# Order of weight loads and gate groups at the start, and halves in the last output block, of a linear-attention and spiking-FFN layer

## What was changed

The two halves of wg are issued right behind those of wv, without a statistic between them. The loads of chunks 4 to 7 of x wait for the first half of wg in place of the second half of wv, and the loads of chunks 8 to 11 no longer wait for wg. The gate groups of supertile 0 run directly behind its v groups, ahead of the transposes of chunks 4 to 7 and of the q groups of supertile 1; ScalarE and VectorE follow that order. Chunk 8 takes its statistics on VectorE as chunks 0 to 7 do. The last of the 64 output blocks, NL, is projected in two halves of 256 features into two banks, then counted, gated, summed and stored half by half, with the residual sum on VectorE; block 62 goes through the ordinary path, its `wom` ahead of its `pjs`.

```diff
+    NX0 = min(9, NCH)
+    NL, HW = NB - 1, FH // 2
+    def lbank(h):
+        return bank[(3 + NL % 3, 0)[h]]
+    def lhalf(ap, h):
+        return ap[:, h * HW:(h + 1) * HW]
...
-    GORDER = ([(0, kind, i) for kind in "qkv" for i in range(4)]
-              + [(0, "g", 0), (0, "g", 1)] + [(1, "q", i) for i in range(4)]
-              + [(0, "g", 2), (0, "g", 3)]
+    GORDER = ([(0, kind, i) for kind in KINDS for i in range(4)]
+              + [(1, "q", i) for i in range(4)]
...
-    GBANK0 = (0, 1, 2, 4, 5, 6, 7, 0, 1, 2, 4, 5, 6, 4, 0, 1, 2, 7, 5, 6)
+    GBANK0 = (0, 1, 2, 4, 5, 6, 7, 0, 1, 2, 4, 5, 6, 4, 5, 6, 0, 1, 2, 7)
...
 # TensorE
+        def pjl(h):
+            if h == 0:
+                e.wait_ge(v_ac, 5 * (NL - 3) + 5)
+            for ft in range(NFT):
+                m = e.matmul(lbank(h)[:, 0:HW], HF[:, ft * SW + 3 * CH:ft * SW + 4 * CH],
+                             pj[:, ft * D + FH + h * HW:ft * D + FH + (h + 1) * HW],
+                             start=ft == 0, stop=ft == NFT - 1)
+            m.then_inc(p_pl, 1)
...
             vgroup(0, i)
+        for i in range(4):
+            if i % 2 == 0:
+                e.wait_ge(d_wt["wg"][i // 2], 16)
+            bank_free(gnum(0, "g", i))
+            qkg(0, "g", i)
 
         xt(4)
...
             qkg(1, "q", j, 0, 2 * CH)
-        e.wait_ge(d_wt["wg"][0], 16)
-        for i in range(2):
-            bank_free(gnum(0, "g", i))
-            qkg(0, "g", i)
         xt(6)
...
             qkg(1, "q", j, 2 * CH, SW)
-        e.wait_ge(d_wt["wg"][1], 16)
-        for i in range(2, 4):
-            bank_free(gnum(0, "g", i))
-            qkg(0, "g", i)
...
-                for n in range(8 * s, min(8 * s + 8, NB - 2)):
+                for n in range(8 * s, min(8 * s + 8, NL)):
                     wom(n)
                     pjs(n)
-        for n in (NB - 2, NB - 1):
-            pjs(n)
-        for n in (NB - 2, NB - 1):
-            wom(n)
+        for h in range(2):
+            pjl(h)
+        wom(NL)
...
 # ScalarE
         vcopy(0, 1)
-        xnorm0(4)
         vcopy(0, 2)
...
         vcopy(0, 3)
-        for c in range(5, 8):
-            xnorm0(c)
         gate(0, 0)
+        xnorm0(4)
         gate(0, 1)
-        if NCH > 8:
-            lnsum(8)
-            lnsq(8)
-        for i in range(4):
-            phi(1, "q", i)
+        xnorm0(5)
         gate(0, 2)
+        xnorm0(6)
         gate(0, 3)
+        xnorm0(7)
+        phi(1, "q", 0)
+        phi(1, "q", 1)
+        if NX0 > 8:
+            xnorm0(8)
+        phi(1, "q", 2)
+        phi(1, "q", 3)
...
 # VectorE
-                if n < NB - 2:
-                    ot(n)
-        for k in range(5):
-            count(NB - 1, k)
-        ot(NB - 2)
-        gg(NB - 1)
-        ot(NB - 1)
...
+                ot(n)
+        e.wait_ge(d_out[NL % 3], 16 * (NL // 3))
+        e.wait_ge(d_xo[NL % 3], 16 * (NL // 3 + 1))
+        for h in range(2):
+            y, ac = lbank(h)[:, 0:HW], lhalf(AC[NL % 2], h)
+            e.tensor_scalar(out=ac, in0=y, scalar1=THS[0], scalar2=1.0, op0=ALU.is_gt,
+                            op1=ALU.mult)._wait_ge(p_pl, h + 1).then_inc(v_cl, 1)
+            for k in range(1, 5):
+                e.scalar_tensor_tensor(out=ac, in0=y, scalar=THS[k], in1=ac, op0=ALU.is_gt,
+                                       op1=ALU.add)._wait_ge(v_cl, 5 * h + k).then_inc(v_cl, 1)
+        e.wait_ge(p_wo, NB)
+        for h in range(2):
+            ac, gh, oh = [lhalf(b, h) for b in (AC[NL % 2], GG[NL % 2], OT[NL % 3])]
+            e.scalar_tensor_tensor(out=gh, in0=lhalf(TG[NL % 2], h), scalar=1.0, in1=ac,
+                                   op0=ALU.add, op1=ALU.mult
+                                   )._wait_ge(a_tl, h + 1).then_inc(v_gl, 1)
+            e.scalar_tensor_tensor(out=oh, in0=lhalf(bank[6 + NL % 2], h), scalar=0.1, in1=gh,
+                                   op0=ALU.mult, op1=ALU.mult
+                                   )._wait_ge(v_gl, h + 1).then_inc(v_ol, 1)
+            e.tensor_tensor(out=oh, in0=oh, in1=lhalf(XO[NL % 3], h), op=ALU.add
+                            )._wait_ge(v_ol, h + 1).then_inc(v_end, 1)
...
 # GpSimd
-        for i in range(2):
-            wload(wv, wv_d, i * 2048, (i + 1) * 2048, d_wt["wv"][i])
-        scale_bias(4)
-        scale_bias(5)
-        for i in range(2):
-            wload(wg, wg_d, i * 2048, (i + 1) * 2048, d_wt["wg"][i])
-        scale_bias(6)
-        scale_bias(7)
+        for name, buf, src in (("wv", wv, wv_d), ("wg", wg, wg_d)):
+            for i in range(2):
+                wload(buf, src, i * 2048, (i + 1) * 2048, d_wt[name][i])
+        for c in range(4, NX0):
+            scale_bias(c)
...
 # SyncE
-        e.wait_ge(d_wt["wv"][1], 16)
+        e.wait_ge(d_wt["wg"][0], 16)
         for c in range(4, 8):
             xload(c)
-        e.wait_ge(d_wt["wg"][1], 16)
         for c in range(8, min(12, NCH)):
             xload(c)
```

More of the change, by code:

```diff
@@ L169, in build_program @@
     g_ot = sem("g_ot")
+    p_pl, v_cl, a_tl, v_gl, v_ol, d_ol = [
+        sem(n) for n in ("p_pl", "v_cl", "a_tl", "v_gl", "v_ol", "d_ol")]
+    NL, HW = NB - 1, FH // 2
[3 more added lines that the diff above has]
+        return ap[:, h * HW:(h + 1) * HW]
     def tok(b, c, n):
@@ L221, in xn_ready @@
     def xn_ready(c):
-        return (a_xn0, c + 1) if c < 8 else (g_xn, c - 7)
+        return (a_xn0, c + 1) if c < NX0 else (g_xn, c - NX0 + 1)
     def fbank(f):
@@ L528, in lnsq @@
         def lnsq(c):
-            e.wait_ge(a_sum, c - 7)
-            e.wait_ge(g_mean, c - 7)
+            e.wait_ge(a_sum, c - NX0 + 1)
+            e.wait_ge(g_mean, c - NX0 + 1)
             st = STATS[c % 4]
@@ L644, in act_program @@
                 tanh(n)
-        tanh(NB - 1)
+        e.wait_ge(v_gg, NL - 1)
+        for h in range(2):
+            e.activation(lhalf(TG[NL % 2], h), lhalf(AC[NL % 2], h), AF.Tanh, scale=0.1
+                         )._wait_ge(v_cl, 5 * h + 5).then_inc(a_tl, 1)
     def dve_program(e):
@@ L793, in dve_program @@
                 phi(0, kind, i)
[L794 to L799, removed]
         e.wait_ge(a_tb, 21)
@@ L803, in dve_program @@
                         ).then_inc(v_su, 1)
-        xrcopy(6)
-        xrcopy(7)
+        for c in range(4, 8):
+            bn(c)
+        for c in range(4, 8):
+            xrcopy(c)
+        if NX0 > 8:
+            bn(8)
         for i in range(4):
@@ L880, in stats_mean @@
             e.tensor_scalar(out=st[:, 1:2], in0=st[:, 0:1], scalar1=-1.0 / D, scalar2=0.0,
-                            op0=ALU.mult, op1=ALU.add)._wait_ge(a_sum, c - 7
+                            op0=ALU.mult, op1=ALU.add)._wait_ge(a_sum, c - NX0 + 1
                                                                 ).then_inc(g_mean, 1)
@@ L886, in xnorm @@
             e.tensor_scalar(out=st[:, 3:4], in0=st[:, 2:3], scalar1=1.0 / D, scalar2=EPS_LN,
-                            op0=ALU.mult, op1=ALU.add)._wait_ge(a_sq, c - 7
+                            op0=ALU.mult, op1=ALU.add)._wait_ge(a_sq, c - NX0 + 1
                                                                 ).then_inc(g_var, 1)
             e.tensor_tensor(out=st[:, 4:5], in0=st[:, 3:4], in1=MHALF[:], op=ALU.pow
-                            )._wait_ge(g_var, c - 7).then_inc(g_rstd, 1)
+                            )._wait_ge(g_var, c - NX0 + 1).then_inc(g_rstd, 1)
             e.tensor_scalar(out=XN[c % 2][:], in0=XB[c % 4][:], scalar1=st[:, 1:2],
                             scalar2=st[:, 4:5], op0=ALU.add, op1=ALU.mult
-                            )._wait_ge(g_rstd, c - 7).then_inc(g_xn, 1)
+                            )._wait_ge(g_rstd, c - NX0 + 1).then_inc(g_xn, 1)
         def qgm(c):
@@ L929, in pool_program @@
             scale_bias(2 + i)
-        for i in range(2):
-            wload(wv, wv_d, i * 2048, (i + 1) * 2048, d_wt["wv"][i])
-        scale_bias(4)
-        scale_bias(5)
-        for i in range(2):
-            wload(wg, wg_d, i * 2048, (i + 1) * 2048, d_wt["wg"][i])
-        scale_bias(6)
-        scale_bias(7)
+        for name, buf, src in (("wv", wv, wv_d), ("wg", wg, wg_d)):
[3 more added lines that the diff above has]
+            scale_bias(c)
         e.wait_ge(a_tb, 21)
         qgm(0)
-        if NCH > 8:
-            stats_mean(8)
-            xnorm(8)
         npiece = 0
@@ L1024, in store @@
         def store(n):
[L1025 to L1028, removed]
+            e.wait_ge(g_ot, n + 1)
             e.dma_start(out=out_rows(n, out_d), in_=OT[n % 3][:]
@@ L1064, in sp_program @@
                 xrload(s + 1)
-            for n in range(8 * s, 8 * s + 8):
+            for n in range(8 * s, min(8 * s + 8, NL)):
                 store(n)
@@ L1070, in sp_program @@
                     yload(s + 1)
+        for h in range(2):
+            e.wait_ge(v_end, h + 1)
+            e.dma_start(out=lhalf(out_rows(NL, out_d), h), in_=lhalf(OT[NL % 3], h)
+                        ).then_inc(d_ol, 16)
         for i in range(3):
```

(3 more changed lines are left out.)

## The computation

```python
xn = layernorm(x)                                  # x: (8, 4096, 1024) float32
# attention: 8 heads of 64, phi(u) = elu(u) + 1
q, k, v = phi(xn @ W_Q.T), phi(xn @ W_K.T), xn @ W_V.T
S = g4 * S + outer(k_t, v_t); z = g3 * z + k_t     # recurrence over the tokens
out = (S . q_t) / (z . q_t + 1e-6)
y = (out * sigmoid(xn @ W_g_w.T + W_g_b)) @ W_O.T
# FFN with five spiking steps
h = square(relu(xn @ W_fc.T))                      # 1024 -> 4096
f = spike_count(h @ W_proj.T) / 5                  # 4096 -> 1024
x = x + y * silu(f)
```

## Baseline

| | before |
|---|---|
| median of the timed executions | 1264.46 us |
| the profiled execution's own time | 1265.25 us |
| its span (slowest core, core 4) | 1263.7 us |
| spans of the 8 cores | 1258.1 to 1263.7 us |
| TensorE matmul busy | 1221.7 us (97%) |
| VectorE busy | 700.3 us (55%) |
| ScalarE busy | 379.4 us (30%) |
| GpSimd busy | 220.6 us (17%) |
| share of TensorE in the chain that ended last | 93% |

### Its profile

How to read it: one execution, slowest core, us unless ns; L and a number is a source line. 1 busy time by engine, 2 the same in 40 slices (tenths; PEclk the granted TensorE clock), 3 DMA queues, 4 the chain that set the end, 5 groups by cost and what they waited for, 6 DMA issues and landing times.

```text
span 1263.7 us, 18381 instructions; the slowest of 8 cores (1258.1 to 1263.7 us)
## 1 busy us (share of the span) xinstructions
PE 1221.7 (97%) x6722; PEld 590.0 (47%) x6850; DVE 700.3 (55%) x1098; ACT 379.4 (30%) x642; POOL 220.6 (17%) x296
## 2 busy tenths in 40 slices
PE   5699999999999999999999999999999999999997
PEld 3355555555544444444444444444444444444443
DVE  4367777776736544654465355536544653565366
ACT  4666667654220131023103301320131023003200
POOL 2254554532201100110010011001100110110011
PEclk9899999999999999999999999999999999999999
DMA  9667767421881201210121012002201220211011
GB/s 164 199 155 179 166 165 177 125 80 29 139 175 51 84 17 43 74 52 17 67 68 50 24 61 84 17 34 67 67 17 50 68 66 1 67 67 50 1 51 58
DMA packets 40890, 98.86 MB, mean 78 GB/s; under 512 B 4321, under 2 KB 12642, under 8 KB 38754
## 3 DMA queue, kind: packets, MB, share of 16 engines
q1 hardware_dynamic: 34320, 75.64, 17.7%
q0 software_dynamic: 6336, 22.02, 11.3%
q10 hardware_dynamic: 146, 0.00, 0.0%
HBM read 90.31 MB, written 29.36 MB: 95 GB/s over the span
## 4 chain that ended last, share of the span: by engine, by line
PE 93%; DMA 2%; DVE 2%; issue 1%; ACT 1%; POOL 0%; SPq 0%; DVEq 0%; ACTq 0%
PE pb L352 35%; PE pb L333 35%; PE pb L250 11%; PE pb L371 4%; PE pb L263 4%; DMA wv_sb<-wv 1%; PE pb L237 1%; DMA XB<-x_tok 1%; DVE AT L683 1%; PE pb L299 1%; PE pb L310 1%; PE pb L278 1%; PE pb L270 1%; PE pb L317 1%; DVE K L678 0%
## 5 line engine op out<-in xcount | busy, mean ns | idle before, releaser
L352 PE MATMUL pb<-pj_sb,HF 128*128 128x512 bf16 x2007 | 449.3, 379 | 2.2
L333 PE MATMUL pb<-XRF,fc_sb 128*128 128x512 bf16 x1756 | 385.9, 379 | 1.9
L352 PEld LDWEIGHTS pb<-pj_sb,HF 128*128 128x128 bf16 x2048 | 200.4, 98 | 241.6
L727 DVE TENSOR_TENSOR HF<-RL,pb 128x512 bf16<-128x512 bf16 x256 | 175.8, 687 | 232.2 <-ACT RL L570 232.2
L333 PEld LDWEIGHTS pb<-XRF,fc_sb 128*128 128x128 bf16 x1792 | 175.3, 98 | 211.4
L570 ACT ACTIVATE RL<-pb 128x512 bf16<-128x512 f32 x256 | 153.1, 598 | 322.2 <-PE pb L333 313.3
L986 POOL TENSOR_TENSOR OT<-OT,XO 128x512 f32<-128x512 f32 x63 | 79.7, 1265 | 806.6 <-DVE OT L757 806.6
L742 DVE SCALAR_TENSOR_TENSOR AC<-pb,AC 128x512 bf16<-128x512 f32 x256 | 176.7, 690 | 7.8
L575 ACT ACTIVATE TG<-AC 128x512 bf16<-128x512 bf16 x64 | 40.3, 629 | 432.7 <-DVE AC L742 432.7
L738 DVE TENSOR_SCALAR AC<-pb 128x512 bf16<-128x512 f32 x64 | 44.2, 691 | 157.4 <-PE pb L352 157.4
L749 DVE SCALAR_TENSOR_TENSOR GG<-TG,AC 128x512 bf16<-128x512 bf16 x64 | 45.3, 708 | 39.1 <-ACT TG L575 39.0
(11 more groups left out here) (88 smaller groups left out, 868.8 us busy)
## 6 DMA issues: line engine op xcount, KB each, us to landing
XB<-x_tok SPq DMA_DIRECT2D x32, 512.0 KB, 7.3
XO<-x_tok SPq DMA_DIRECT2D x64, 256.0 KB, 3.0
out<-OT SPq DMA_DIRECT2D x64, 256.0 KB, 2.3
fc_sb<-fc POOLq DMA_DIRECT2D x16, 512.0 KB, 7.5
pj_sb<-pj POOLq DMA_DIRECT2D x16, 512.0 KB, 12.4
XRF<-xr_s SPq DMA_DIRECT2D x7, 1024.0 KB, 4.8
xr_s<-XRB SPq DMA_DIRECT2D x4, 1024.0 KB, 6.8
xr_s<-XRA SPq DMA_DIRECT2D x4, 1024.0 KB, 6.8
```

The lines of the kernel that those rows point to most:

```text
L333: m = e.matmul(fbank(f), fc[:, (ft * 8 + dk) * P:(ft * 8 + dk + 1) * P], xr[:, dk * SW:(dk + 1) * SW], start=dk == 0, stop=dk == 7)
L352: m = e.matmul(bank[3 + n % 3], HF[:, ft * SW + t * CH:ft * SW + (t + 1) * CH], pj[:, ft * D + d * FH:ft * D + (d + 1) * FH], start=ft == ...
L727: e.tensor_tensor(out=HF[:, ft * SW:(ft + 1) * SW], in0=RL[f % 2][:], in1=fbank(f), op=ALU.mult)._wait_ge(a_rf, f + 1).then_inc(v_h, 1)
```

## Timing with the edit

The edit hardly moved the run time (-0.24%).

The changed kernel took 1262.07 us (median of 9 runs), against 1264.48 us for the kernel before on the same chip. The ratio is 0.9976 with a 95% interval of 0.9965 to 0.9987, about 3 us less. Executions in which one half of the chip ran at a lower clock are in the median (1261.0 us without them) and not in the ratio; the profiled execution took 1261.0 us.

A forecast was written before the change was run, and what follows sets the result against it. The prediction took TensorE to bound the kernel between its two ends. The head's 8.4 us, less about 1 us going back, plus 0.7 us in the tail, gave 8 us off 1264.5: 1256.5 us, range 1252.5 to 1262.

The forecast's parts named there:

- The head's mechanism: Before the loop: wg, issued right behind wv, lands near 42 us; gate groups fill 41.7 to about 49 us.
- The head's size: Before the loop: the loop starts near 61.3 us, 8.4 us earlier.
- two clean q passes: Head, supertile 1: two q passes of 3.65 us each, beside 2.5 us per pair of transposes with copies.
- The pass of 5.13 us: Head of the kernel before: one q pass said to run near half clock after TensorE had idled.
- The loop's edge: At the loop's start: about 1 us goes back, as the last q evacuations end behind the first k group.
- The tail: After the last projection: halves save perhaps 2 us, block 62's projection and half-width matmuls return about 1.3; 0.7 us net.
- That TensorE bounds the middle: Between head and tail: TensorE bounds the kernel, so what the ends lose or gain reaches the total unshrunk.
- The rival: Head: wg shares wv's bandwidth, v groups up to 6 us late, loop past 71 us, about 1266 us; no own chance.

## Review

### Why the gain was 3 us and not 8

The prediction was 1256.5 us, 8 us less; measured were 1262.07 us, about 3 us less. The main cause of the outcome: putting the gate groups into the wait for chunks 4 to 7, which the early wg makes possible, starts the loop 5.3 us sooner (67.2 to 61.9 us, medians of the 8 cores), and the same order leaves nothing to hide the evacuation of the last q groups, so that the loop's first step, from its first k group to its second, grows from 7.22 to 10.94 us. With the gate groups back in their old places that step took 7.21 us. In means over the cores, which add up, the head gains 4.9 us, the step takes 3.2 of them back, the tail gains 0.8, and 2.6 us of span are left.

- **The head's mechanism was right.** The prediction said that the gate groups would fill the wait behind the v groups once wg was there, and they did, with no wait between; wg had landed by 39.9 us on core 2, where it said 42. The new order needs the early load: with wg issued late as before, TensorE stood 11.84 us for it (core 0) and the loop started at 75.2 us. With the gate groups back in their old places and wg still early, TensorE stood 6.66 us in their place (core 0) and the loop started at 71.3 us, with VectorE's new order left in place, so that not all of the loss is the load's.
- **The head's size was wrong: 8.4 us forecast, 5.3 measured.** The step that failed is "two clean q passes" of 3.65 us with 2.5 us for each pair of transposes. The first pass took 5.32 us in the median (1.7 us more), and on 7 of 8 cores a part of it ran at a granted clock of 0.50. It started 3.4 us behind the gate groups, and the second pass 2.9 us behind the first, together 1.3 us more than assumed; the kernel before already had 3.1 us between a gate group and its second pass on core 4. Another 0.9 us came from reading core 4, where the v groups' end and the loop's start lay 28.0 us apart before; the median of the cores is 27.1 us. The gate groups were 0.4 us quicker than assumed. The pass of 5.13 us that the prediction called near half clock had 0.50 to about 54 us and the full clock behind it: twice 3.65 us would be half clock throughout.
- **The loop's edge was the other step that failed: "about 1 us goes back"; 3.7 us did.** The estimate saw the q evacuations end behind the first k group. It left out that the change puts chunk 8's normalization (1.23 us) between them on ScalarE, that VectorE has the next products behind them in its queue, and that TensorE's clock can fall behind such a pause. TensorE stood 2.05 us there, at the product with the carried state. With the v group put ahead of that product the step took 8.69 us; with chunk 8 put behind the evacuations it took 8.31 us; with both it took 7.56 us, and the kernel 1258.26 us. That accounts for 3.4 of the 3.7 us. The fall of the clock accounts for about 1.6 us of it on the five cores that it hit (10.9 to 11.1 us, against 9.2 to 9.5 on the others).
- **The tail was right**: 0.7 us forecast, 0.8 measured. Behind the last projection 1.8 us are won, and 1.0 us is paid ahead of its end, for block 62's output projection and the half-width matmuls. No run had the tail alone; the six variants keep it, and all have 7.8 to 8.6 us behind the last projection, against 10.4 before.
- **That TensorE bounds the middle was right**: from the second step to the last projection it took 1176.2 us before and 1177.2 after, and 1177.1 to 1177.2 in all six variants, whatever the head did. What the head gains or loses reaches the end whole.
- **The rival, that wg would take bandwidth from wv and start the v groups up to 6 us late, did not come about**: they started at 32.8 us against 32.9. The Trainium skill says ("DMA: Bandwidth & Descriptors", section "Two DMAs through the same engine are not ordered") that within one queue of one DMA engine descriptors start in order though they need not complete so; these starts agree in kind, since wg was issued behind wv. Chunks 4 to 7 did come later, as their loads now wait for wg: the loads started 2.8 us later (medians), and on three of 8 cores VectorE then waited 0.2 to 1.2 us for a chunk, the three on which the q pass came more than 3.4 us behind the gate groups.

### What to carry to other kernels

Work that is moved to fill one wait is taken from the place where it stood: look at what it hid there, here the last 2.9 us of the q evacuations, which two gate groups had covered (66.4 to 69.3 us on core 4 before). Write out the order of every engine over the new edge, not only TensorE's, and look for independent work that can cross the wait; here a v group that needed only the second of four evacuations. A load issued earlier and the work that uses it earlier can gain only together, so they are judged as a pair: here the new order with the late load took 1274.81 us, about 10 us more than the kernel before.

### What the runs showed of the hardware

The granted clock at the first q pass of supertile 1 is not settled by the pause ahead of it. With only the loop's v group moved, which changes nothing before that pass, the pass came 3.36 us behind the gate groups on all 8 cores (3.37 on one) and took 3.65 us on six of them and 5.32 on two. In the changed kernel four of the five cores with that same pause took 5.32 us. On core 2 of the run with the v group moved, TensorE's timeline shows, from the transposes of chunk 5:

```profile
47.69 0.61 PE L248 MATMUL pb<-cb_sb,XN 128*128 128x128 bf16 x8 [1.33 <-DVE XRA L688]
49.27 5.32 PE L261 MATMUL pb<-XRA,wq_sb 128*128 128x256 bf16 x32 [0.98 <-DVE XRA L688]
```

and on core 0 of the same run:

```profile
48.68 0.61 PE L248 MATMUL pb<-cb_sb,XN 128*128 128x128 bf16 x8 [1.33 <-DVE XRA L688]
50.27 3.65 PE L261 MATMUL pb<-XRA,wq_sb 128*128 128x256 bf16 x32 [0.98 <-DVE XRA L688]
```

On core 2 the granted clock was 1.00 through the pause and 0.50 from 50 to 52 us; on core 0 it stayed at 1.00. A pause of 3.0 us gave both outcomes too: the pass took 3.65 us on all 8 cores with wg issued late, and on three of the six cores with that pause where the statistics of chunk 7 ran later.

The Trainium skill says ("TensorE: Matmul & The Clock Gate", Part 1) that the number of slow matmuls at a kernel's start varies from run to run of the same kernel. Here two cores of one run differ in the middle of a kernel, which is alike in kind. What decides it on a given core stays open, and with it 1.7 us of the head; the span of one core moved by more than that between executions (core 7 of the changed kernel: 1256.1 to 1260.2 us).
